# The order of all four engines, the banks, the softmax sums and half of group 0's queries, changed in a fused attention and expert-choice kernel

### What does this kernel compute?

```python
x  = L0_attn_x                      # (8, 256, 128), one sequence per core
xn = layernorm(x)                   # no affine part
# attention, 8 heads of 128, chunks of 64 tokens
q = rms_norm(xn @ Wq.T) * gain;  k = rms_norm(xn @ Wk.T);  v = xn @ Wv.T
g = sigmoid(xn @ Wg.T + bg)
y_in = softmax(mask(q k.T / sqrt(128))) v               # inside each chunk of 64
gamma = exp(sum over the chunk of log g)
y_cross = q @ state;  state = state * gamma + k.T v     # over the 4 chunks
attn = (y_in + y_cross) @ Wo.T
# expert choice: 8 experts, each takes its 64 most probable tokens
probs = softmax(xn @ gate_w).T;  g, m = top_k(probs, 64)
h = gelu(xn[m] @ w1) @ w2                               # 128 -> 512 -> 128
ffn = bfloat16(scatter_add(g * h))
out = x + attn + ffn
```

### What does the change do?

All four engines get a new written order, and the steps new banks. On TensorE the gather of the experts' tokens now comes ahead of both turns of the attention weights, and all six output products come behind the experts' second layer; tile 0's last product is the last step. VectorE does all rankings and the one-hots ahead of the masks of both groups. The exponentials no longer sum as they go; VectorE sums them. The second halves of group 0's queries are projected in three rounded passes: ScalarE rounds that half of Wq, GpSimd makes its rest. The roundings of group 1's query weights and their rest move to VectorE, tile 1's rest of tokens to GpSimd. Of the scalings of group 1's queries by their norms both move to ScalarE, head by head. VectorE takes group 0's softmax product and the copy of the gathered tokens. The loads and stores of SyncE are not touched: it still asks for tile 0's output first.

The diff, cut:

```diff
-    pe_steps = ["xT0", "xT1", "p00qa", "logits", "p01qa", "p01q", "p00q", "pT", "p00k", "p01k", "p10k", "N0", "p10q",
-                "N1", "p11k", "T00q", "T00k", "V01", "T01k", "T01q", "p11q", "T10q", "decayp", "diag0", "T10k", "V10",
-                "V11", "V00", "cross0", "T11q", "T11k", "ends0", "cross1", "turn0", "diag1", "ends1", "O01", "gather",
-                "O00", "gates", "up2", "W1", "up0", "up3", "up1", "W0", "turn1", "dn0", "dn1", "dn2", "dn3", "O10",
-                "O12", "sc", "O02", "O11"]
-    act_steps = ["cxT1", "hxT0", "gexp", "hxT1", "wh0k", "zexp", "q01q", "wh1q", "cpT", "s00q", "q00k", "q01k",
-                 "q10k", "zln", "ln00", "r000", "ln01", "r001", "cN0", "s10q", "cN1", "ln10", "q11k", "r010", "c00q",
-                 "c00k", "c01k", "c01q", "s11q", "decaye", "ln11", "r011", "c10q", "c10k", "cV01", "exp0", "cV10",
-                 "c11q", "c11k", "ce0", "cV00", "AT00", "AT01", "picked", "exp1", "gelu2", "gelu0", "gelu1", "gelu3",
-                 "cW0", "yh0", "AT10", "yh1", "yh2", "yh3", "moe_l"]
-    dve_steps = ["slot", "st0", "st1", "mv0", "mv1", "xc0", "xc1", "cxT0", "lg", "gmax", "z", "gsh", "gsum", "ginv",
-                 "probs", "zn", "lxT1", "za", "wl0k", "wh1k", "wl1k", "s01q", "s00k", "s01k", "s10k", "ra00", "logg",
-                 "rb00", "ra01", "rn00", "rb01", "n00q", "rn01", "n00k", "n01k", "n01q", "ra10", "rb10", "s11k",
-                 "rn10", "n10q", "r00", "n10k", "r11", "r40", "r71", "ra11", "msk0", "rb11", "max0", "rn11", "decay",
-                 "r10", "n11q", "n11k", "r31", "r41", "inv0", "r70", "r30", "r60", "r20", "r21", "r51", "r50", "r61",
-                 "r01", "hot0", "hot1", "identb", "msk1", "max1", "ce1", "cV11", "gate0", "gate1", "cw1", "inv1",
-                 "cW1", "yl0", "AT11", "yl1", "cw0", "yl3", "yl2", "moe", "res", "out0", "out1"]
-    pool_steps = ["later0", "slot_i", "ident0", "tie0", "ident", "tie1", "whole0", "whole", "AZ0", "causal0", "later",
-                  "var", "gain", "ev", "mhalf", "lxT0", "rstd", "causal1", "xn1", "part0", "xn0", "AZ1", "part1",
-                  "left1", "part2", "causal2", "wl1q", "lp0", "xnh", "ll1", "lp1", "left2", "ll2", "tie2", "lp2",
-                  "xnl", "attn0", "part3", "attn1"]
+    pe_steps = ["xT0", "xT1", "p00qa", "logits", "p01qa", "p00q", "p01q", "pT", "p01k", "p00k", "p10k", "N0", "p11k",
+                "p10q", "p11q", "V10", "N1", "V00", "T01k", "V11", "T00k", "T01q", "T10k", "decayp", "T11k", "V01",
+                "T00q", "cross0", "T11q", "T10q", "diag0", "ends0", "diag1", "cross1", "gather", "W1", "W0", "gates",
+                "ends1", "up0", "up3", "up2", "up1", "dn0", "turn1", "turn0", "dn1", "dn2", "dn3", "O00", "O01", "sc",
+                "O11", "O02", "O12", "O10"]
+    act_steps = ["hxT0", "cxT1", "wh0qb", "hxT1", "gexp", "wh0k", "s00q", "cpT", "q01q", "q01k", "q00k", "zexp",
+                 "q10k", "ln01", "zln", "ln00", "r001", "r000", "cN0", "q11k", "s10q", "s11q", "ln10", "ln11", "r010",
+                 "r011", "cN1", "cV00", "c01k", "n11q", "c00k", "c01q", "decaye", "n10q", "c00q", "c11k", "c10k",
+                 "c11q", "c10q", "cV10", "cV11", "cV01", "ce0", "exp0", "exp1", "gelu0", "gelu1", "cW0", "AT10",
+                 "gelu2", "gelu3", "AT01", "AT11", "yh0", "yh2", "yh3", "yh1", "moe_l"]
+    dve_steps = ["st0", "mv0", "xc0", "st1", "mv1", "xc1", "cxT0", "lg", "gmax", "z", "gsh", "zn", "gsum", "ginv",
+                 "identb", "probs", "wl0k", "za", "wh1q", "wh1k", "wl1q", "wl1k", "s01q", "s01k", "s00k", "s10k",
+                 "ra01", "logg", "ra00", "rb01", "rb00", "rn01", "rn00", "n01q", "n00k", "s11k", "n01k", "n00q",
+                 "ra10", "ra11", "rb10", "rb11", "rn10", "rn11", "r20", "n10k", "n11k", "r40", "r10", "r21", "r01",
+                 "r41", "r60", "r51", "r71", "r61", "r11", "r31", "r50", "r00", "r70", "r30", "hot1", "hot0", "msk0",
+                 "msk1", "max0", "picked", "max1", "decay", "gate0", "gate1", "ce1", "cW1", "sum1", "inv1", "sum0",
+                 "inv0", "attn0", "cw1", "AT00", "cw0", "yl1", "yl3", "yl0", "yl2", "moe", "res", "out1", "out0"]
+    pool_steps = ["slot_i", "later0", "mhalf", "ident0", "causal0", "ident", "var", "rstd", "whole0", "lxT0", "wl0qb",
+                  "ev", "lxT1", "causal1", "tie0", "part0", "xn0", "AZ0", "part1", "tie1", "left1", "part2", "left2",
+                  "lp0", "gain", "ll1", "whole", "lp1", "tie2", "later", "slot", "ll2", "lp2", "xn1", "part3", "AZ1",
+                  "xnh", "xnl", "causal2", "attn1"]
...
-        home = {"XT0": 0, "XT1": 1, "P00q": 2, "LG": 3, "P01q": 4, "PT": 5, "P00k": 6, "P01k": 7, "P10k": 0,
-                "N0": 1, "P10q": 3, "N1": 5, "P11k": 1, "T00q": 2, "T00k": 6, "V01": 5, "T01k": 7, "T01q": 4, "P11q": 2, "T10q":
-                6, "DEC": 7, "DB0": 3, "T10k": 4, "V10": 0, "V11": 7, "V00": 6, "XB0": 3, "T11q": 4, "T11k": 5, "EB0": 2, "XB1":
-                1, "AB0": 0, "DB1": 4, "EB1": 5, "OB1": 2, "GB": 6, "OB0": 0, "GATE": 4, "UP2": 6, "W1": 5, "UP0": 7, "UP3": 4,
-                "UP1": 1, "W0": 5, "AB1": 6, "Y0": 7, "Y1": 1, "Y2": 4, "Y3": 5, "SB": 7}
+        home = {"XT0": 0, "XT1": 1, "P00q": 2, "LG": 3, "P01q": 4, "PT": 5, "P01k": 6, "P00k": 7, "P10k": 0,
+                "N0": 1, "P11k": 3, "P10q": 5, "P11q": 1, "V10": 4, "N1": 7, "V00": 6, "T01k": 2, "V11": 7, "T00k": 6, "T01q":
+                0, "T10k": 2, "DEC": 3, "T11k": 1, "V01": 6, "T00q": 0, "XB0": 3, "T11q": 5, "T10q": 0, "DB0": 1, "EB0": 2,
+                "DB1": 5, "XB1": 0, "GB": 4, "W1": 7, "W0": 6, "GATE": 1, "EB1": 2, "UP0": 5, "UP3": 4, "UP2": 1, "UP1": 2,
+                "Y0": 7, "AB1": 5, "AB0": 2, "Y1": 6, "Y2": 0, "Y3": 1, "OB0": 4, "OB1": 3, "SB": 2}
...
+            def rest_half(half):
+                cols = slice(half * GW // 2, (half + 1) * GW // 2)
+                return pool.tensor_tensor(wqk_hl[:, 0, 1, cols], wqk_in[:, 0, cols], wqk_hl[:, 0, 0, cols].bitcast(fp32),
                                          ALU.subtract)
...
+            done("mhalf", pool.memset(mhalf[:, :], -0.5))
...
+            done("rstd", pool.tensor_tensor(rstd[:, :], var[:, :], bc(mhalf[:, :], P, HT), ALU.pow))
+            done("whole0", pool.memset(whole[:, :], 0.0))
             pool.wait_ge(act_step, act_at["hxT0"])
             done("lxT0", tokens_rest(0))
-            done("rstd", pool.tensor_tensor(rstd[:, :], var[:, :], bc(mhalf[:, :], P, HT), ALU.pow))
+            pool.wait_ge(act_step, act_at["wh0qb"])
+            done("wl0qb", rest_half(1))
+            done("ev", pool.tensor_scalar(ev[:, :], var[:, :], P * RMS_EPS, 0.0, ALU.mult, ALU.add))
+            pool.wait_ge(act_step, act_at["hxT1"])
+            done("lxT1", tokens_rest(1))
...
+            def project_half_split(t, half):
+                cols, rows = slice(half * GW // 2, (half + 1) * GW // 2), slice(t * P, (t + 1) * P)
+                for n, (a, b) in enumerate(((0, 0), (1, 0), (0, 1))):
+                    mm = pe.matmul(psum(f"P0{t}q")[:, cols], xT_hl[:, a, rows], wqk_hl[:, 0, b, cols], start=(n == 0),
+                                   stop=(n == 2))
                 return mm
...
-            pe.wait_ge(load_q0[1], 16)
-            done("p01q", project_half(1, 1))
-            done("p00q", project_half(0, 1))
+            pe.wait_ge(pool_step, pool_at["wl0qb"])
+            done("p00q", project_half_split(0, 1))
+            pe.wait_ge(pool_step, pool_at["lxT1"])
+            done("p01q", project_half_split(1, 1))
             pe.wait_ge(dve_step, dve_at["probs"])
             done("pT", turn_probs())
             pe.wait_ge(dve_step, dve_at["wl0k"])
+            done("p01k", project_split(0, 1, "k"))
...
+            done("diag1", diag_plain(1))
+            done("cross1", cross(1))
+            pe.wait_ge(act_step, act_at["cV10"])
+            pe.wait_ge(dve_step, dve_at["hot0"])
+            pe.wait_ge(pool_step, pool_at["xnl"])
+            done("gather", gather())
...
+            done("dn0", down(0))
             pe.wait_ge(pool_step, pool_at["attn1"])
             done("turn1", turn_attn(1))
-            pe.wait_ge(act_step, act_at["gelu0"])
-            pe.wait_ge(load_2[0], 16)
-            done("dn0", down(0))
             pe.wait_ge(act_step, act_at["gelu1"])
+            pe.wait_ge(dve_step, dve_at["attn0"])
+            done("turn0", turn_attn(0))
+            pe.wait_ge(act_step, act_at["cW0"])
             pe.wait_ge(load_2[1], 16)
             done("dn1", down(1))
-            pe.wait_ge(act_step, act_at["gelu3"])
+            pe.wait_ge(act_step, act_at["gelu2"])
+            pe.wait_ge(dve_step, dve_at["cw1"])
             pe.wait_ge(load_2[2], 16)
             done("dn2", down(2))
-            pe.wait_ge(act_step, act_at["cW0"])
+            pe.wait_ge(act_step, act_at["gelu3"])
             pe.wait_ge(load_2[3], 16)
             done("dn3", down(3))
-            pe.wait_ge(act_step, act_at["AT10"])
-            pe.wait_ge(dve_step, dve_at["AT11"])
```

(158 more changed lines are left out.)

303 lines of the change are left out of this document (128 added, 175 removed).

### What does the profiler show before the change?

The page is one execution under the profiler, slowest core; times in us unless marked ns, Lnnn a source line. Parts: engine busy times, 40 slices in busy tenths (PEclk is TensorE's granted clock), DMA queues, the critical chain, the costliest instruction groups (busy, mean ns, idle before and its releaser), DMA issues.

```text
span 50.4 us, 1311 instructions; the slowest of 8 cores (49.8 to 50.4 us)
## 1 busy us (share of the span) xinstructions
PE 42.4 (84%) x484; PEld 35.6 (71%) x484; DVE 33.6 (67%) x106; ACT 32.4 (64%) x110; POOL 14.9 (29%) x43
## 2 busy tenths in 40 slices
PE   0005999999999997999999999699999999999800
PEld 0002797678988783974696899299999899999700
DVE  0166037983799999999979999999650059501810
ACT  4500307997999999969999990069999983203000
POOL 4877783888427740000008200000070000000000
DMA  0590999892029999999899999700000000000030
GB/s 0 124 102 24 297 357 232 200 374 75 0 94 224 253 354 185 192 370 312 253 370 283 305 370 344 283 3 0 0 0 13 0 0 0 13 0 0 0 91 13
DMA packets 3190, 7.71 MB, mean 153 GB/s; under 512 B 360, under 2 KB 1008, under 8 KB 3184
## 3 DMA queue, kind: packets, MB, share of 16 engines
q1 hardware_dynamic: 3184, 7.62, 51.7%
HBM read 7.48 MB, written 0.14 MB: 151 GB/s over the span
## 4 chain that ended last, share of the span: by engine, by line
PE 51%; DVE 29%; ACT 9%; DMA 4%; issue 1%
PE bank L384 9%; DVE ahead L788 9%; PE bank L418 8%; PE bank L340 8%; PE bank L425 7%; DVE qk L774 6%; ACT ex L642 5%; PE bank L345 4%; DMA xs_in<-xs 4%; DVE ssq L770 4%; PE bank L356 2%; DVE onehot L821 2%; PE bank L462 2%; PE bank L390 2%; PE bank L432 2%; DVE ra L825 1%
## 5 line engine op out<-in xcount | busy, mean ns | idle before, releaser
L788 DVE SCALAR_TENSOR_TENSOR ahead<-probs_row,probs,tie 128x256 bf16<-128x256 f32 x16 | 7.6, 525 | 0.0
L283 POOL TENSOR_TENSOR attn<-ex,sinv 128x512 f32<-128x512 f32 x2 | 2.1, 1074 | 17.2 <-DVE sinv L988 8.7
L384 PE MATMUL bank<-vS,AT 128*128 128x128 f32 x48 | 6.2, 279 | 0.0
L345 PE MATMUL bank<-wqk_hl,xT_hl 128*128 128x512 f32 x18 | 6.1, 475 | 0.0
L384 PEld LDWEIGHTS bank<-vS,AT 128*128 128x128 f32 x48 | 5.8, 192 | 0.4 <-issue 0.2
L642 ACT ACTIVATE ex<-masked,neg_max 128x64 f32<-128x64 f32 x16 | 5.3, 336 | 0.0
L774 DVE TENSOR_TENSOR qk<-bank,rn 128x512 f32<-128x512 f32 x8 | 5.2, 686 | 0.0
L356 PE MATMUL bank<-ident,qk 128*128 128x128 f32 x32 | 4.4, 275 | 0.4 <-DVE qk L774 0.4
L356 PEld LDWEIGHTS bank<-ident,qk 128*128 128x128 f32 x32 | 3.6, 140 | 1.5 <-ACT qT L607 0.8
L345 PEld LDWEIGHTS bank<-wqk_hl,xT_hl 128*128 128x128 f32 x18 | 3.9, 235 | 0.7
L340 PE MATMUL bank<-wqk_in,xT 128*128 128x256 f32 x8 | 4.1, 672 | 0.2 <-DVE xT L868 0.2
(11 more groups left out here) (139 smaller groups left out, 94.7 us busy)
## 6 DMA issues: line engine op xcount, KB each, us to landing
w_in<-w SPq DMA_DIRECT2D x8, 512.0 KB, 12.7
probs_row<-probs_dram SPq DMA_DIRECT2D x2, 512.0 KB, 6.2
wqk_in<-wk_T SPq DMA_DIRECT2D x2, 256.0 KB, 5.7
wv_in<-wv SPq DMA_DIRECT2D x2, 256.0 KB, 7.2
wo_in<-wo_T SPq DMA_DIRECT2D x2, 256.0 KB, 7.2
wqk_in<-wq_T SPq DMA_DIRECT2D x2, 128.0 KB, 3.8
wqk_in<-wq_T SPq DMA_DIRECT2D x1, 256.0 KB, 5.8
xs_in<-xs SPq DMA_DIRECT2D x1, 140.5 KB, 2.2
```

The source lines that it names most:

```text
L345: mm = pe.matmul(psum(f"P{g}{t}{w}")[:, :], xT_hl[:, a, rows], wqk_hl[:, wi, b, cols], start=(n == 0), stop=(n == 2))
L384: mm = pe.matmul(out_sums(dst), AT[:, g, h, blk, :], vS[:, src, g * G + h, :], start=(first and h == 0), stop=(last and h == G - 1))
L788: return dve.scalar_tensor_tensor(out=ahead[:, t, e, :], in0=probs_row[:, e, :], scalar=probs[:, t, e:e + 1], in1=tie[:, t, :], op0=ALU.su ...
```

### How fast was the old version?

| | |
|---|---|
| time, median of 3 | 52.56 us (52.35 to 52.77) |
| profiled execution's own time, and its span | 52.23 us, 50.4 us |
| spans of the 8 cores | 49.8 to 50.4 us |
| PE busy | 42.4 us (84%) |
| VectorE busy | 33.6 us (67%) |
| ScalarE busy | 32.4 us (64%) |
| GpSimd busy | 14.9 us (29%) |
| granted TensorE clock, every core | 1.0 |
| chain that ended last, by engine | PE 51%; DVE 29%; ACT 9%; DMA 4%; issue 1% |

### What was predicted before the run?

TensorE was taken to bound the kernel. From 52.56 us: less 0.8 (half projections), less 0.2 (earlier start), plus 0.4 (stores), new stalls and old gaps taken as equal, gave 51.9 us, range 50.9 to 53.0.

### Did it help?

The edit cost 2.5% of the run time.

The new kernel takes 54.09 us (median of 4 runs, 53.71 to 54.25), the kernel before 52.59 us beside it (4 runs, 52.35 to 52.77): 1.025 times as long, interval 1.0196 to 1.0312. The prediction was 51.9 us. In this and all later ratios, runs that lay over 1.5% above the fastest of their kernel, or in which one half of the chip was over 1% later than the other, are left out; with 8 cores and first loads that land unevenly this also leaves out runs with late loads, so medians of all runs are given beside the ratios.

A forecast was written before the change was run, and what follows sets the result against it.

The forecast's parts named there:

- TensorE bounds this kernel, and a new order wins its work and its gaps.: From 23.6 to 32.1 us TensorE is busy 8.0 of 8.5 us; reordering wins only its work, gaps and run ends.
- Two half projections, 0.92 to 0.5 us each, 0.8 us less: Two fp32 half projections of queries leave TensorE's path; each rounded half put at 0.5 us: 0.8 us less.
- Their roundings should be hidden: Roundings of the query halves go to ScalarE and GpSimd while TensorE does first halves and logits; no cost expected.
- The old gaps, about 1 us, go; I take these as equal: Old gaps of about 1 us set equal to 0.7 us of scatter stall plus some tenths of mid-kernel bank waits.
- Centring tile 0 first, 0.2 us.: At the start, centring tile 0 ahead of tile 1's statistics lets TensorE begin about 0.2 us sooner.
- Both stores behind the last sum, +0.4 us.: At the end, both stores wait for VectorE's last sum, so the last one leaves about 0.4 us later.
- The scatter's stall, 0.7 us: Scatter waits for four rests of y; only two output products cover rounding and rests: some 0.7 us of stall.
- the strongest way to slower: Rounded y's, rests and scatter, then four output products instead of two, stall TensorE 2 us: 53.3 us.
- The side (slower): The outcome slower by over 1%, given 0.14; faster by over 1% had 0.52, within 1% 0.34.
- The shorter exponentials are off the path: Exponentials lose the accumulator read, 0.19 us each; taken to be off the path, with no term in the sum.
- Rankings and gather 3 to 4 us earlier.: 4.39 us of rankings, holding the gather until 32.15 us, come 3 to 4 us earlier; moved attention work fills that.

### Why was the prediction wrong?

**The main cause.** The kernel became slower (1.025, 54.09 against 52.59 us) because the time is that of the slowest of eight cores, the weights of the first projections land at another time on each core, and the new start passes a late landing on to the end. The old order had idle time in its first 14 us that took much of a delay up: group 0's keys, landing anywhere from 6.4 to 8.0 us, moved `logg` (the small addition behind VectorE's first sums of squares, by which both kernels can be compared) only between 13.8 and 14.5 us, and all cores ended at 49.8 to 50.4 us. In the new kernel these keys landed from 7.2 to 9.5 us, `logg` came from 13.3 to 16.4 us, and the cores ended at 48.8 to 51.9 us. A straight line through the cores gives 0.3 us of `logg` for a microsecond of landing before (8 cores) and 0.6 us in the new kernel (14 cores of two profiles; 0.8 with the two latest, of which one had slow matmuls throughout). Behind `logg` the new kernel is the faster one, by 0.45 us, so the loss lies ahead of it. And when both kernels first waited for all these weights, the new order was 0.9 us faster from there to the end (45.8 to 46.3 against 46.6 to 47.2 us, cores at full clock).

**Where the room went.** The change put two passes over group 1's query weights, their rounding and their rest, on VectorE ahead of its first sums; the rounding had been ScalarE's and the rest GpSimd's. The prediction has no term for this. From its rounding of group 1's keys to `logg` VectorE had stood idle for 0.3 to 1.3 us on every core before, and now it does so on three of eight only (0.2 to 0.7 us), which waited for squares behind slow key matmuls. Where VectorE waited for group 1's keys, `logg` followed their landing after 4.2 to 4.3 us (four new cores) against 3.6 to 3.7 us (four cores of the old kernel with the keys' loads put later). These two passes were not put back alone, so their share of the loss is read from cores and not from a run.

**How the slowest core's loss divides.** Core 3, the slowest in the new profile, came to `logg` at 16.4 us, the latest core before at 14.5: 2.0 us later. What follows is an estimate from the rows just given. Group 1's keys landed at 11.5 us on core 3. With 3.65 us from there the old order would have had `logg` at 15.2: 0.7 us are the landing itself. With 4.25 us the new order would have had it at 15.8: 0.6 us are the two passes. The last 0.7 us come with the key matmuls, which took 4.21 us for nine and, just ahead of the last sum, left VectorE idle for 0.59 us. Of the sum of 2.0 the faster rest of the new kernel gives 0.45 us back, and 1.5 us are left, which is what the times differ by. The second slowest core (51.5 us) is no proof against the order: its first half of the queries' weights landed at 6.96 us and the turn of the probabilities came 4.1 us later, and on a core of the old kernel (keys' loads later) with 6.16 us it came 4.4 us later, so the old order passes that delay on too.

**The rate.** Nine key matmuls took 4.21 us in the new kernel, each but the first 628 ns long, with starts 426 to 427 ns apart, where TensorE had run rounded halves and then waited 0.80 us for the keys' rest. In the old kernel with the keys' loads later they took 2.37 us (231 to 236 ns from start to start, 397 ns long), where it had waited 0.70 us and fp32 halves had run back to back from 6.85 to 9.55 us. In the new kernel the granted clock shows 1.00 throughout and so does not tell the two apart. The Trainium skill, "TensorE: Matmul & The Clock Gate", Part 1: The HAM clock gate, has the array at 1.2 GHz cold and at 2.4 GHz warm, with 426.7 ns from start to start of 512-column matmuls cold and 215.7 ns warm. The slow rows agree with the cold figure, the fast ones lie some 7 to 9% above the warm one; the Trainium skill also warns, in the same part, that such clock records can be unreliable, and no record here shows a lower clock at this place. That the rounded halves are what leaves TensorE slow is not shown: the slow rate held for eight or nine of the first nine key matmuls on 3 of 24 cores with the rounded halves (one in the new kernel, none when it ran again, two with later keys) and on none of the 32 profiled cores with fp32 halves, but one core of the new kernel's second run had rounded halves, a wait of 0.92 us and fast key matmuls from the first. Without late keys the old kernel too started its keys with one to four slow matmuls, on six of eight cores. No edit switched the rate alone.

**"TensorE bounds this kernel, and a new order wins its work and its gaps."** This is the step that failed first. TensorE's share of the chain of waits fell from 51% to 30%. The prediction took away gaps of TensorE and its waits without asking who would stand at the end of the next wait. It is VectorE: on the slowest core the chain stays on it from 15.8 to 31.7 us, on the fastest from 8.3 us on, and it is busy for 12.59 of 12.60 us behind `logg`, so a wait ahead of it now counts in full.

**"Two half projections, 0.92 to 0.5 us each, 0.8 us less".** Mis-sized. From the start of tile 1's first half to the turn of the probabilities it is 2.70 us with fp32 halves and 2.28 us with rounded ones: 0.42 us for both. The price of the rounded half came from a later stretch with matmuls of 396 ns at the fast rate. Here the rounded passes of half that width start 213 ns apart, half of the 427 ns of the slow rate.

**"Their roundings should be hidden".** Wrong on cores whose second half of the queries' weights lands late. TensorE waits for GpSimd's rest of it, and ScalarE, which works in its program's order, rounds it ahead of tile 1 and the gate exponential. In the new kernel, with and without late keys, halves that landed at 6.97 to 7.72 us had the turn of the probabilities at 9.95 to 10.70 us; four old cores with 6.76 to 7.38 us had it at 9.54 to 9.55. With the second halves back in fp32, the rounding and rest still made in their places, the kernel took 52.82 us, 0.997 of the kernel before [0.9903, 1.0045], on a chip on which the new kernel with two matmuls added took 53.91. That speaks for the rounded halves as one way in which the delay is passed on, but the unaltered new kernel wasn't run on that chip, so their share of the 2.5% is not measured. On a third chip, with the keys' load late as well, the fp32 halves gave 1.006 where the unaltered new kernel gave 1.005, so they are no cure for every late load.

**"The old gaps, about 1 us, go; I take these as equal" to the new stalls.** The gaps did go, and the undisturbed core is 1.0 us faster (48.8 against 49.8 us), more than the 0.6 us of the sum (its terms give 51.96), since the largest of the stalls that were set against the gaps, the scatter's, did not come. But those gaps were the room for late loads. The sum had no term for that, as it was worked out on one core whose loads landed early enough.

**Centring tile 0 first, 0.2 us.** Right where the loads came in time: the gate logits were there 0.3 us earlier (6.74 us on the fastest core, against 7.05 on most cores before).

**Both stores behind the last sum, +0.4 us.** Too much: from the end of the last sum to the end of the run it is 2.47 us on the slowest core, 2.34 before, so 0.13 us.

**The scatter's stall, 0.7 us, and the strongest way to slower, 2 us of it.** It didn't come: the rests of y end at 44.30 us and the scatter starts at 44.36, as TensorE reaches it. The side (slower) was given 0.14, but by a mechanism that did not occur.

**"The shorter exponentials are off the path".** Wrong in place, though the change in them is a gain: 8 of them stood on the slowest core's chain before, and all 16 stand on it now (31.68 to 35.62 us), with the load of the gelu's table and the gelu behind them (1.28 and 0.61 us). They take 3.94 us for 16, 0.25 us each; with the sum read out it had been 2.65 us for the 8, 0.33 each.

**Rankings and gather 3 to 4 us earlier.** Half of it on the slowest core (30.45 us against 32.15), nearly 5 us on the undisturbed one (27.31 us).

**What stays open.** The size of the loss: 1.025 in the first measurement, 1.005 [1.0002, 1.0098] when the same kernel ran again in another session (1.011 by the medians of all runs); 15% of its cores ended above 51 us there, against 3% of the old kernel's beside it. Group 0's keys landed at 7.4 us on average of the eight cores in the old kernel's profile, at 8.0 in the new one's and at 7.4 in its second one, which goes with the two ratios but is one profile each. With their load put later it was 8.3 us in the old kernel and 8.8 in the new one, and with all weights waited for the last landed at 11.9 and 12.4 us; so whether the new program has a part in when its loads land is neither shown nor excluded. Nor is it known what sets the slow rate.

### What carries over to other kernels?

On several cores, compare the spans of all of them, not the slowest core's rows alone: a change can make the best core faster, leave the typical one where it was and make the run slower. Before you close gaps in the first microseconds, where loads still land, find out from each core's landings which gaps take up a late one, and put nothing that waits for a late load ahead of work, in an engine's order, that does not need it. When you move work onto an engine, ask what it now stands ahead of in that engine's order, also where no one waits for it yet. Price a matmul by rows of the same stretch: at the start the same matmul can take 628 ns in place of 397.

### What did the runs show of the hardware?

- The third and fourth loads of the queue (128 and 256 KB of weights) landed at 4.2 to 7.7 us and, where its place in the queue was left alone, at 5.8 to 9.5 us on the cores of these kernels, with nothing in the program that differs from core to core. The Trainium skill, "HBM Reference", Specifications (TRN2), says that the two NeuronCores of a domain share its bandwidth (about 358 GB/s each, where one alone measures about 425); no run here had a core alone.
- A matmul of 512 columns took 397 or 628 ns, with 231 to 236 or 426 to 427 ns from start to start, under a granted clock that shows 1.00 for both.
- With all first weights waited for, the new kernel had cores at 0.81 to 0.83 of the clock from 28 us in 5 of 5 runs, in pairs of neighbours (0 and 1 in the profile, 0.898 and 0.894 on average), behind a stretch in which TensorE was busy for 6.00 of 6.00 us; the old kernel had none in 4 runs, though on its slowest core TensorE was busy for 6.00 of 6.00 us from 22 to 28 us too, and with the keys' loads later one of its ten runs had cores 0 and 1 at 0.848. The Trainium skill, "TensorE: Matmul & The Clock Gate", Part 1: The HAM clock gate, has in a note on a peak-current limiter 13/16 of the clock (0.81) for the whole die once three cores run dense matmuls; the level agrees with the trace, the extent doesn't: cores 2 and 3 of that die kept 1.000 and 0.997.
